# Expert stage of a graph and mixture-of-experts kernel: the up weights of a tile's two experts copied side by side, and GpSimd's loop written out

## The diff under test

ScalarE copies the up columns (both parts, both matrices, 8 blocks of 128 rows) of a tile's first expert into one buffer, GpSimd those of the second expert, so that both experts' columns lie side by side. One matmul then takes x_hi against both experts and both weight parts (512 columns), and one takes x_lo against both experts' high parts (256 columns), where before there was a pair of matmuls (256 and 128 columns) for each expert. Even tiles use columns of up_hl as buffer, odd tiles the new pair_up. The order of the two weights of a token is settled in the routing stage on GpSimd, so that VectorE's five small instructions per tile become one copy. GpSimd's expert program is written out for all 105 tiles; the DMAs take their indices from columns of tok_T without copying them first. ScalarE writes its part of the sum straight to sum_t.

```diff
-                left = tile(expert, "left", [P, D])
...
-                swap = tile(expert, "swap", [P, 2, 3])
+                pair_up = tile(expert, "pair_up", [P, KD, 2, 2, P], f32r)
                 tok_T = tile(expert, "tok_T", [P, P], i32)
-                take = [tile(expert, f"take{u}", [P, 1], i32) for u in range(2)]
-                put = [tile(expert, f"put{u}", [P, 1], i32) for u in range(2)]
...
+        def staged(u, i, l):
+
+            own = slice(i * H, (i + 1) * H)
+            if u:
+                return pair_up[:, :, l, :, own]
+            both = up_hl[:, l, 0:KD * UP].rearrange("p (d n) -> p d n", n=UP)[:, :, 0:2 * W2]
+            return both.rearrange("p d (w n) -> p d w n", w=2)[:, :, :, SH + i * H:SH + (i + 1) * H]
+
+        def staged_columns(u, d):
+
+            if u:
+                return pair_up[:, d, :, :, :]
+            both = up_hl[:, :, d * UP:d * UP + 2 * W2].rearrange("p l (w n) -> p l w n", w=2)
+            return both[:, :, :, SH:W2]
+
+        def expert_columns(l, of):
+
+            both = up_hl[:, l, 0:KD * UP].rearrange("p (d n) -> p d n", n=UP)[:, :, 0:2 * W2]
+            return both.rearrange("p d (w n) -> p d w n", w=2)[:, :, :, bass.ds(of, H)]
...
+            def order_weights(g):
+
+                n = in_group(g)
+                one, two = probs[:, 0, 0:n], probs[:, 1, 0:n]
+                pool.wait_ge(S["probs_ready"], g + 1)
+                pool.tensor_tensor(out=swap[:, 2, 0:n], in0=one, in1=two, op=ALU.add)
+                order.done(pool.tensor_tensor(out=swap[:, 1, 0:n], in0=one, in1=two, op=ALU.subtract))
+                order.wait()
+                order.done(pool.tensor_tensor(out=swap[:, 1, 0:n], in0=swap[:, 0, 0:n], in1=swap[:, 1, 0:n],
+                                              op=ALU.mult))
+                order.wait()
+                order.done(pool.tensor_tensor(out=chosen[:, 0:n, 0], in0=swap[:, 1, 0:n], in1=two, op=ALU.add))
+                order.wait()
+                pool.tensor_tensor(out=chosen[:, 0:n, 1], in0=swap[:, 2, 0:n], in1=chosen[:, 0:n, 0],
+                                   op=ALU.subtract).then_inc(S["chosen_ready"], 1)
...
-            def gather_rows(j, c):
-                t = j * 4 + c
-                u = c % 2
-                wait(pool, S["rows_done"], t - 1)
-                wait(pool, S["w_ready"], t - 1)
-                wait(pool, rows_loaded[u], (j * 2 + c // 2) * 16)
-                pool.sem_inc(S["copies_begun"], 1)
-                order.done(pool.tensor_copy(take[u][:, :], tok_T[:, bass.ds(t, 1)]))
-                order.wait()
+            def gather_rows(t):
+                u = t % 2
+                if t >= 2:
+                    pool.wait_ge(S["rows_done"], t - 1)
+                    pool.wait_ge(S["w_ready"], t - 1)
                 pool.sem_inc(S["gathers_begun"], 1)
                 pool.indirect_dma_start(
                     out=rows_t[:, u, :], out_offset=None, in_=normed,
-                    in_offset=bass.IndirectOffsetOnAxis(ap=take[u][:, :], axis=0),
+                    in_offset=bass.IndirectOffsetOnAxis(ap=tok_T[:, t:t + 1], axis=0),
                     bounds_check=N - 1, oob_is_err=False).then_inc(rows_loaded[u], 16)
 
-            def add_sum(j, c):
-                t = j * 4 + c
-                u = c % 2
-                wait(pool, sum_added[u], (j * 2 + c // 2) * 16)
+            pool.wait_ge(S["tab_loaded"], 16)
+            pairs = [pool.alloc_register(f"second_of{i}") for i in range(4)]
+
+            def stage_second(t):
+                pool.load(pairs, tile_tab[0:1, t * 4:t * 4 + 4])
+                of = [pool.snap(pairs[i], min_val=0, max_val=(NE - 1) * H) for i in range(2)]
+                if t >= 2:
+                    pool.wait_ge(S["up2_done"], t - 1)
                 pool.sem_inc(S["copies_begun"], 1)
-                order.done(pool.tensor_copy(put[u][:, :], tok_T[:, bass.ds(t, 1)]))
-                order.wait()
+                for l in range(2):
+                    last = pool.tensor_copy(staged(t % 2, 1, l), expert_columns(l, of[1]))
+                last.then_inc(S["second_staged"], 1)
+
+            def add_sum(t):
+                u = t % 2
                 pool.wait_ge(S["sum_ready"], t + 1)
                 pool.sem_inc(S["gathers_begun"], 1)
                 pool.indirect_dma_start(
-                    out=out, out_offset=bass.IndirectOffsetOnAxis(ap=put[u][:, :], axis=0),
+                    out=out, out_offset=bass.IndirectOffsetOnAxis(ap=tok_T[:, t:t + 1], axis=0),
                     in_=sum_t[:, u, :], in_offset=None, bounds_check=N - 1, oob_is_err=False,
                     compute_op=ALU.add).then_inc(sum_added[u], 16)
 
-            def expert_step(j, c):
-                if is_tile(j, c + 2, BT) and (not isinstance(j, int) or c >= 0):
-                    gather_rows(j, c + 2)
-                if is_tile(j, c - 3, BT):
-                    add_sum(j, c - 3)
-
-            for c in range(2):
-                gather_rows(0, c)
-            for c in range(-1, 5):
-                expert_step(0, c)
-            with pool.Fori(0, EXPERT_LOOP) as j:
-                order.enter(j, 4 * 2)
-                for v in range(4):
-                    expert_step(j, v + 5)
-            order.leave(EXPERT_LOOP)
-            for c in range(4 * EXPERT_LOOP + 5, BT + 3):
-                expert_step(0, c)
+            order.wait()
+            for t in range(2):
+                gather_rows(t)
+            for t in range(-1, BT + 3):
+                if 0 <= t < BT - 2:
+                    gather_rows(t + 2)
+                if t + 1 < BT:
+                    stage_second(t + 1)
+                if 0 <= t - 3 < BT:
+                    add_sum(t - 3)
...
+            act.wait_ge(S["tab_loaded"], 16)
+            pairs = [act.alloc_register(f"first_of{i}") for i in range(4)]
+
+            def stage_first(j, c):
+                t = j * 4 + c
+                act.load(pairs, tile_tab[0:1, bass.ds(t * 4, 4)])
+                of = [act.snap(pairs[i], min_val=0, max_val=(NE - 1) * H) for i in range(2)]
+                wait(act, S["up2_done"], t - 1)
+                act.sem_inc(S["stagings_begun"], 1)
+                for l in range(2):
+                    last = act.activation(staged(c % 2, 0, l), expert_columns(l, of[0]), ACT.Copy)
+                last.then_inc(S["first_staged"], 1)
+
             def left_of(j, c):
                 t = j * 4 + c
                 act.wait_ge(S["down2_done"], t + 1)
                 act.wait_ge(S["w_ready"], t + 1)
-                wait(act, S["sum_ready"], t)
-                act.activation(left[:, :], dp[:, :], ACT.Identity, scale=w_two[:, c % 4, 0:1]
+                wait(act, sum_added[c % 2], (j * 2 + c // 2) * 16)
+                act.activation(sum_t[:, c % 2, :], dp[:, :], ACT.Identity, scale=w_two[:, c % 4, 0:1]
                                ).then_inc(S["left_ready"], 1)
...
+                    stage_first(j, c + 1)
...
             def sum_of(j, c):
                 t, u = j * 4 + c, c % 2
                 dve.wait_ge(S["left_ready"], t + 1)
-                wait(dve, sum_added[u], (j * 2 + c // 2) * 16)
                 dve.scalar_tensor_tensor(out=sum_t[:, u, :], in0=tg[:, :], scalar=w_two[:, c % 4, 1:2],
-                                         in1=left[:, :], op0=ALU.mult, op1=ALU.add).then_inc(S["sum_ready"], 1)
+                                         in1=sum_t[:, u, :], op0=ALU.mult, op1=ALU.add).then_inc(S["sum_ready"], 1)
 
             def weights(j, c):
 
                 t, u, v = j * 4 + c, c % 2, c % 4
                 dve.wait_ge(rows_loaded[u], (j * 2 + (c // 2 + 1)) * 16)
-                one, two = rows_t[:, u, D:D + 1], rows_t[:, u, D + 1:D + 2]
-                dve.tensor_tensor(out=swap[:, u, 0:1], in0=rows_t[:, u, D + 2:D + 3], in1=rows_t[:, u, D + 3:D + 4],
-                                  op=ALU.is_lt)
-                dve.tensor_tensor(out=swap[:, u, 1:2], in0=one, in1=two, op=ALU.subtract)
-                order.done(dve.tensor_tensor(out=swap[:, u, 2:3], in0=one, in1=two, op=ALU.add))
-                order.wait()
-                order.done(dve.scalar_tensor_tensor(out=w_two[:, v, 0:1], in0=swap[:, u, 0:1], scalar=swap[:, u, 1:2],
-                                                    in1=two, op0=ALU.mult, op1=ALU.add))
-                order.wait()
-                dve.tensor_tensor(out=w_two[:, v, 1:2], in0=swap[:, u, 2:3], in1=w_two[:, v, 0:1], op=ALU.subtract
-                                  ).then_inc(S["w_ready"], 1)
+                wait(dve, S["sum_ready"], t - 3)
+                dve.tensor_copy(w_two[:, v, :], rows_t[:, u, D:D + 2]).then_inc(S["w_ready"], 1)
...
+                both = pu[:, 0, :].rearrange("p (l w i h) -> p l w i h", l=2, w=2, i=2)
                 for i in range(2):
-                    last = dve.tensor_tensor(out=h_t[:, i, :, :],
```

(51 more changed lines are left out.)

## The computation

```python
# N = 10000 rows of D = 1024, float32; 10000 edges; E = 8 routed experts, top 2; 2 shared; H = 64
x = x + _L0_gnn_ref(_layernorm(x), W, a, src, dst)
xn = _layernorm(x)
scores = softmax(xn @ gate_w + gate_b)
weights, indices = top_k(scores, 2)
# for each expert n: (silu(xn @ w1[n] + b1[n]) * (xn @ w2[n] + b2[n])) @ w3[n] + b3[n]
routed = sum over the 2 chosen experts of weights * expert(xn)
shared = mean over the 2 shared experts
x = x + shared + routed
```

## The kernel as it stood

| what | value |
|---|---|
| median of three runs | 2528.61 us |
| the profiled execution's own time | 2531.78 us |
| its span in the profile | 2530.0 us |
| TensorE matmul busy, whole span | 2312.6 us (91%) |
| VectorE / ScalarE / GpSimd busy, whole span | 71% / 44% / 46% |
| 2100 to 2166 us, ten tiles: busy TensorE / VectorE / ScalarE / GpSimd | 66.00 / 49.72 / 27.28 / 30.85 us |
| same stretch: granted TensorE clock, DMA engines' busy share | 1.00 of full, 0.69 |

### One profiled run, no edit

One profiled execution on the slowest core, in us unless ns is written; L12 is line 12 of the kernel. 1 busy time (PEld: TensorE's weight loads), 2 busy tenths in 40 slices (PEclk: granted clock), 3 DMA queues, 4 the chain that ended last, 5 costly groups with the idle time before them and its releaser, 6 DMA issues.

```text
span 2530.0 us, 51255 instructions
## 1 busy us (share of the span) xinstructions
PE 2312.6 (91%) x14017; PEld 2027.4 (80%) x14018; DVE 1798.7 (71%) x5369; ACT 1104.0 (44%) x1696; POOL 1165.1 (46%) x1408
## 2 busy tenths in 40 slices
PE   3999999999999999936888888888599999999997
PEld 2888888888888888835777777778499999999996
DVE  8666666666666666526888888888477777777775
ACT  3322232222222232226777777776134444443442
POOL 5555554555555554422444444443244444444443
PEclk9999999999999999978999999999799999999998
DMA  5344444555555555556888888887444677776530
GB/s 196 118 133 142 142 136 132 147 150 149 137 148 156 158 148 145 136 141 235 245 250 248 245 244 247 239 247 206 119 77 103 150 162 150 153 159 142 105 62 3
DMA packets 182988, 405.23 MB, mean 160 GB/s; under 512 B 74410, under 2 KB 89454, under 8 KB 182634
## 3 DMA queue, kind: packets, MB, share of 16 engines
q0 software_dynamic: 83248, 206.89, 34.1%
q1 hardware_dynamic: 99706, 197.94, 25.7%
HBM read 249.76 MB, written 227.80 MB: 189 GB/s over the span
## 4 chain that ended last, share of the span: by engine, by line
PE 73%; DVE 13%; issue 8%; DMA 3%; POOL 1%; ACT 1%; DVEq 0%; SPq 0%; POOLq 0%; ACTq 0%
PE hp L1485 34%; PE pu L1643 11%; PE agg L1503 6%; PE pu L1645 4%; PE tp L1631 4%; DVE x L1168 3%; DVE xnT_lo L1192 2%; PE dp L1669 2%; PE tg L1669 2%; PE tg L1670 2%; PE dp L1670 2%; DVE z_t L1205 2%; PE dp L1585 2%; PE pu L1654 1%; DMA listed<-tok,place_idx 1%
## 5 line engine op out<-in xcount | busy, mean ns | idle before, releaser
L1485 PE MATMUL hp<-w_hi,aggT_hi 128*128 128x512 f32 x1264 | 404.6, 401 | 0.0
L1643 PE MATMUL pu<-up_hl,x_hi 128*128 x1680 | 401.9, 336 | 0.6 <-DVE h_t L1431 0.6
L1485 PE MATMUL hp<-w_hi,aggT_lo 128*128 128x512 f32 x1264 | 397.3, 395 | 0.0
L1485 PE MATMUL hp<-w_lo,aggT_hi 128*128 128x512 f32 x1264 | 397.1, 395 | 0.0
L1645 PE MATMUL pu<-up_hl,x_lo 128*128 x1680 | 374.3, 223 | 0.0
L1645 PEld LDWEIGHTS pu<-up_hl,x_lo 128*128 128x128 f32 x1680 | 323.0, 192 | 0.0
L1643 PEld LDWEIGHTS pu<-up_hl,x_hi 128*128 128x128 f32 x1680 | 317.5, 189 | 1.2 <-issue 1.1
L755 POOL DMA_INDIRECT out<-sum_t,put x105 | 167.8, 1598 | 286.1 <-DVE w_two L1408 198.2
L1485 PEld LDWEIGHTS hp<-w_lo,aggT_hi 128*128 128x128 f32 x1264 | 237.6, 188 | 57.7
L1485 PEld LDWEIGHTS hp<-w_hi,aggT_lo 128*128 128x128 f32 x1264 | 237.5, 188 | 57.2
L1485 PEld LDWEIGHTS hp<-w_hi,aggT_hi 128*128 128x128 f32 x1264 | 232.1, 189 | 50.2
(11 more groups left out here) (229 smaller groups left out, 5500.7 us busy)
## 6 DMA issues: line engine op xcount, KB each, us to landing
acc<-result SPq DMA_DIRECT2D x79, 520.0 KB, 4.9
x_in<-in_x SPq DMA_DIRECT2D x79, 512.0 KB, 4.6
normed<-xn SPq DMA_DIRECT2D x78, 512.0 KB
out<-z_t SPq DMA_DIRECT2D x78, 512.0 KB
up_raw<-in_up SPq DMA_DIRECT2D x38, 136.0 KB, 4.9
src_keys<-in_keys SPq DMA_DIRECT2D x79, 64.0 KB, 2.9
w_raw<-in_w SPq DMA_DIRECT2D x8, 512.0 KB, 9.8
second_d<-first SPq DMA_DIRECT2D x1, 4096.0 KB, 13.2
```

Source lines behind the costliest of these rows:

```text
L1485: mm = pe.matmul(out_ap[:, c0:c1], left, right[:, c0:c1], start=s, stop=e)
L1643: pe.matmul(to, x_hi[:, u, d, :], own, start=d == 0 and i == 0, stop=False, skip_group_check=True)
```

## Measured

Change in run time: -2.2%.

The kernel after takes 2477.28 us (median of 4 runs, 2469.28 to 2480.98) against 2528.57 us before: 51 us less by the medians. The recorded ratio of the two kernels is 0.9782, with a 95% interval of 0.9766 to 0.9798; of 2528.6 us that is 55 us less. The two do not agree exactly; the kernel before took 2527.7 to 2532.1 us here and 2530.5 to 2536.1 beside the experiments. The forecast was 2449 us, 80 us less.

A forecast was written before the change was run, and what follows sets the result against it. The prediction took TensorE to bound the expert stage: 0.85 us less per tile, 90 us over 105 tiles, off 2528.57 us, with some 10 us given back, makes 2449 us; range 2430 to 2525 us.

The forecast's parts named there:

- TensorE's saving: Expert stage: one 512- and one 256-column matmul per block cut a tile from 6.6 to 5.75 us, 90 us over 105 tiles.
- ScalarE and GpSimd have room for the copies: Expert stage, per tile: ScalarE reaches 4.9 us, GpSimd 5.5 to 6.2 us with copies of 1.2 to 1.5 us each.
- the way to a slower kernel: Expert stage: GpSimd copies take 2.2 us or more, its program 7.6 us per tile, kernel about 2630 us; chance of slower 0.14.
- The DMA engines: DMA queues: busy share rises from 0.69 to about 0.8, which should still fit.
- May give back some 10 us: Expert stage: GpSimd, at 5.5 to 6.2 us per tile as long as TensorE, may cost some 10 us of the gain.
- A few more: Routing stage: the work moved into it may give back a few us more of the gain.

## Looking back

### Why the direction was right and 28 us of the gain did not come

The kernel after took 2477.3 us, 51 us less than before, where 80 us less were forecast. The gain is TensorE's: wide matmuls cut a tile from 6.6 to 5.755 us. The missing part has two causes: VectorE's gating instructions were held up by GpSimd's copies (16 us of the expert stage), and the ordering of a token's two weights, moved from VectorE in the expert stage to GpSimd in the routing stage, made the routing stage longer (17 to 18 us of the whole kernel).

**TensorE's saving, forecast at 0.85 us per tile for one 512-column and one 256-column matmul in place of two pairs: right, and the cause of the gain.** Undisturbed tiles are 5.755 us apart against 5.75 forecast. With the matmuls narrow again and all else of the change kept, the kernel took 2553.7 us, 0.8% more than before the change: all of the gain, and more, comes from the widths. The copies, the written-out program and the small instructions taken away only make room for them, or cost.

**ScalarE and GpSimd have room for the copies: right.** ScalarE's copy takes 1.05 us as forecast (its busy time per tile adds up to 4.8 us, not the 4.9 of the prediction), GpSimd's 1.05, less than the 1.2 to 1.5 assumed, so GpSimd's program fits into a tile, and the way to a slower kernel (2.2 us per copy) was far off. The DMA engines, forecast at about 0.8 busy, were 0.75 busy over 2100 to 2166 us of the kernel after. With a wait added that kept the copies away from the gating they rose to 0.84 over 2166 to 2232 us, and TensorE stood only 1.9 us for gathered rows in 560 us.

**"May give back some 10 us" for GpSimd: the failed step.** It asked only how long GpSimd is busy, not what its copies do to VectorE while they run. VectorE's gating instructions, which have both operands in SBUF, took up to 3.0 us instead of 0.29 or 0.43 when they met a pair of copies, as they ended only behind both; this happened 23 times in 105 tiles. At 6.6 us per tile this cost nothing: with the matmuls narrow again it happened 53 times, and the expert stage took 686.5 us against 685.1 before the change. At 5.755 us per tile it did cost: rows were transposed late, and a group of three tiles lost about a microsecond. With one more wait, that keeps GpSimd's copies behind the gating of an earlier tile, no such instruction was left, and the expert stage took 602.8 instead of 618.6 us (whole kernel 2464.9 us, ratio 0.9734 against 0.9782). So this term was 16 us and came from VectorE.

**"A few more" for the weight ordering moved into the routing stage: mis-sized.** The sum behind 2449 us had no term of its own for it: 2439 us and the 10 of the step above make up the whole. With five tiny GpSimd instructions per four tiles the last output tile of that stage started 14 us late (1793.3 to 1807.4 us). Leaving the ordering out, with the wait above in place, lowered the time from 2464.9 to 2448.1 us. The instructions hold GpSimd for 1.9 us per four tiles, and they stand ahead of DMAs whose end VectorE waits for in the next group. That their place in GpSimd's order is what costs is read from the waits, which cover part of the delay; no run moved them.

With both losses out the kernel took 2448.1 us where before took 2532.4 on the same chip, a ratio of 0.9662; of 2528.6 us that is 2443, 6 below the forecast of 2449. This kernel is no goal that can be had as it stands, as it leaves out the ordering that the result needs. The bare sum behind the forecast, without any give-back, was 2439. The 4 us between are about what the tiles still lack: they are 5.80 to 5.82 us apart in the mean without stretched gating, not 5.755, and for that no run gives the cause. That 2449 lies in the neighbourhood of 2443 is therefore no sign that its 10 us were right: the two losses came to 33 us.

### What to carry to other kernels

Where work is put on GpSimd beside VectorE, list which VectorE instructions read both operands from SBUF and see whether they can fall on the copy; here they lasted until the copies were over, and instructions of this kernel with one operand in PSUM lost nothing. Whether that costs time depends on the room that VectorE has in a tile: it cost nothing at 6.6 us per tile and 16 us of the stage at 5.755. A wait that fixes the order of the two was cheap here, as both had room. And before work is moved to an engine "with idle time", look at what stands behind it in that engine's program, such as DMA issues that others wait for: the ordering of the weights, 1.9 us of GpSimd's time per four tiles, made this kernel 17 to 18 us longer.

### What the runs showed of the hardware

- Two GpSimd copies of 1024 float32 columns, back to back, held a VectorE instruction with two SBUF operands over both (up to 3.0 us), without letting it in between. GpSimd's issue of an indirect DMA (1.0 to 1.6 us) did not hold one up: in the run with the added wait 94 of 96 glu_e between 1860 and 2420 us ran beside one, and none took over 0.36 us.
- The hold-up began in the records up to 0.7 us before the copy did, while the indirect DMA ahead of it was still being issued; the starts of GpSimd's records are rough, and it was not tried what happens in that time. At its usual length, 18 of the 19 stretched instructions between 1860 and 2420 us would have ended before the copy's record began, so that they overlap it is in part a result of the hold-up. What ties them to the copies is where they end: glu_e 0.15 to 0.16 us behind the end of the second copy, glu_two 0.29 us, each time; and that none was left when the copies came later.
- The other way round, a GpSimd subtraction of 4 columns that began 0.11 to 0.14 us after a long VectorE addition of two SBUF operands ended 0.06 us behind it (1.14 to 1.18 us instead of 0.2, 14 of 14 times); three that began 0.07 to 0.08 us before such an addition took their usual 0.2 us. This is read from the trace; no run isolates it.
- Per block of 128 rows, two pairs of matmuls (256 and 128 columns each) took 0.46 us, one pair of 512 and 256 columns 0.35 us: as many columns in half as many matmuls. Why a column costs more in the narrow ones was not tested.
